# Cross attention of 16 token pairs: exponentials per head straight from the score banks, probabilities turned by the DMA queue and weighed one pair later

**Profile.** The page is one execution under the profiler, slowest core; times in us unless marked ns, Lnnn a source line. Parts: engine busy times, 40 slices in busy tenths (PEclk is TensorE's granted clock), DMA queues, the critical chain, the costliest instruction groups (busy, mean ns, idle before and its releaser), DMA issues.

```text
span 867.4 us, 15796 instructions
## 1 busy us (share of the span) xinstructions
PE 824.8 (95%) x5872; PEld 502.2 (58%) x5872; DVE 735.7 (85%) x1058; ACT 413.2 (48%) x675; POOL 405.2 (47%) x304
## 2 busy tenths in 40 slices
PE   5889999999999999889999999999999999999996
PEld 4577788877777787634444544544544445445443
DVE  7799999999999989977869779699599698796895
ACT  3366564344444444445445365265355454552650
POOL 2320008988888600026536346256265364362471
PEclk9899999999999999999999999999999999999999
DMA  8057430211111000000001001000000010010001
GB/s 282 2 211 251 169 122 27 71 48 48 48 48 48 0 0 2 1 1 1 1 1 48 1 1 50 1 12 36 0 36 12 0 48 0 0 48 0 13 37 49
DMA packets 16546, 38.53 MB, mean 44 GB/s; under 512 B 1665, under 2 KB 2177, under 8 KB 16513
## 3 DMA queue, kind: packets, MB, share of 16 engines
q1 hardware_dynamic: 16512, 38.09, 12.4%
HBM read 29.69 MB, written 8.39 MB: 44 GB/s over the span
## 4 chain that ended last, share of the span: by engine, by line
PE 48%; ACT 3%; DVE 3%; issue 2%; DMA 0%; ACTq 0%; DVEq 0%; SPq 0%
PE R L1095 26%; PE Z L1084 19%; DVE gw L1199 2%; ACT gf L1162 2%; PE SB L1109 2%; ACT sq L1173 1%; PE SB L1076 1%; PE XB L1076 1%; ACT gw L1168 1%; DVE s L1204 1%; PE XB L1117 0%; DMA out<-ob 0%; DVE s L1207 0%; DVE ob L1236 0%; DVE g_st L136 0%
## 5 line engine op out<-in xcount | busy, mean ns | idle before, releaser
L1095 PE MATMUL R<-wt,gw 128*128 128x512 f16 x1024 | 236.6, 379 | 8.5 <-DVE gw L1199 8.5
L1050 POOL TENSOR_TENSOR s<-s,sq 128x512 f32<-128x512 f32 x112 | 159.3, 1422 | 133.4 <-ACT sq L1173 131.3
L1162 ACT ACTIVATE gf<-Z 128x512 f32<-128x512 f32 x128 | 75.7, 591 | 223.3 <-PE Z L1084 223.3
L1199 DVE SCALAR_TENSOR_TENSOR gw<-gf,wsc,gw 128x512 f16<-128x512 f32 x128 | 136.9, 1070 | 44.6 <-ACT gw L1168 44.2
L1095 PEld LDWEIGHTS R<-wt,gw 128*128 128x128 f16 x1024 | 99.6, 98 | 123.4 <-issue 12.5
L1207 DVE TENSOR_TENSOR s<-s,gf 128x512 f32<-128x512 f32 x112 | 150.5, 1344 | 0.0
L1084 PE MATMUL Z<-g_xt,wt 128*128 128x512 f16 x512 | 117.9, 379 | 1.1 <-PEq L562 1.1
L1084 PE MATMUL Z<-g_xt_odd,wt 128*128 128x512 f16 x512 | 117.7, 379 | 0.0
L1168 ACT ACTIVATE gw<-gf,wsc 128x512 f16<-128x512 f32 x128 | 92.5, 722 | 4.4
L681 PE MATMUL psum<-wo,ot 128*128 128x512 f16 x384 | 88.2, 379 | 6.7 <-DVE ot L852 6.7
L196 PE MATMUL psum<-xt,wq 128*128 128x256 f16 x768 | 91.4, 273 | 0.7 <-DVE pr L952 0.7
(11 more groups left out here) (148 smaller groups left out, 1114.1 us busy)
## 6 DMA issues: line engine op xcount, KB each, us to landing
xs<-x SPq DMA_DIRECT2D x16, 512.0 KB, 5.7
wt<-w_ffn SPq DMA_DIRECT2D x8, 1024.0 KB, 5.3
wc<-w_ffn SPq DMA_DIRECT2D x16, 512.0 KB, 3.3
out<-ob SPq DMA_DIRECT2D x32, 256.0 KB, 2.0
wt<-wk_t SPq DMA_DIRECT2D x1, 1024.0 KB, 6.0
wt<-wq_t SPq DMA_DIRECT2D x1, 1024.0 KB, 8.1
wt<-wv_t SPq DMA_DIRECT2D x1, 1024.0 KB, 11.1
wt<-wo_t SPq DMA_DIRECT2D x1, 1024.0 KB, 13.1
```

Of the source, the lines that this page charges most:

```text
L1050: g_.tensor_tensor(s12[:, 1], s12[:, 1], sq[:, h % 4], ALU.add).then_inc(s2_done, 1)
L1095: last = mm(R[tt][:, :], gw[:, a, h, tt * P:(tt + 1) * P], wpr[:, h, :], start=(h == 0 and a == 0), stop=(h == HB - 1 and a == 1))
L1162: a_.activation(gf[:, h % GR], Z[h % NZ][:, :], ACT.Gelu, scale=1.0 / X_SCALE).then_inc(gelu_done, 1)
L1199: v.scalar_tensor_tensor(gw[:, 1, h, :], gf[:, h % GR], wsc[:, h:h + 1], gw[:, 0, h, :], ALU.mult, ALU.subtract).then_inc(gw_ready, 1)
```

**Old kernel.**

| what | value |
|---|---|
| time, median of 3 runs | 870.02 us (868.84 to 870.62) |
| the profiled execution: its time, its span | 869.48 us, 867.4 us |
| TensorE busy | 824.8 us (95%) |
| VectorE busy | 735.7 us (85%) |
| ScalarE busy | 413.2 us (48%) |
| GpSimd busy | 405.2 us (47%) |
| first and last transposition of probabilities starts | 51.4 and 364.1 us |
| first matmul of the feed-forward part | 375.99 us |
| GpSimd, ternary weights, `L612`, `L613`, `L615` | 2876, 2924, 2360 ns each |
| VectorE, `L130`, SBUF to SBUF 128x512 f32 | 1131 ns each |
| a load of 512 KB of weights, issue to landing | 3.3 us |
| mean busy share of the DMA engines, 300 to 350 us | 0.00 |

**Task.**

```python
def layer(x, ctx_1024, ...):        # x 2 x 2048 x 512, ctx_1024 2 x 77 x 512, f32
    h = _layernorm(x)
    q = (h @ w_q.T).reshape(B, 2048, 16, 32)
    k, v = (ctx @ w_k.T, ctx @ w_v.T), each reshaped (B, 77, 16, 32)
    attn = softmax(einsum('bqhd,bkhd->bhqk', q, k) * 32 ** -0.5)
    x = x + tanh(g_xattn[0]) * einsum('bhqk,bkhd->bqhd', attn, v).reshape(B, 2048, 512) @ w_o.T
    h = gelu(_layernorm(x) @ absmean(W_fc).T)           # 512 -> 2048
    return x + tanh(g_ffn[0]) * (layernorm(h, ln_w, ln_b) @ absmean(W_proj).T)
```

**Modification.**

- The shift is left out: for each head ScalarE computes exp(scale * score - scale * maximum) straight from the score banks, the negated, scaled maxima being a bias, in 16 instructions of 77 columns in place of one of 1232. The heads are laid out anew so that none crosses a bank (six in each of two banks, four in the third), and the score banks are handed back in two parts.
- The probabilities are split into f16 halves in SBUF, each by one instruction of 1232 columns, and each half is transposed by a DMA of the SyncE queue (128x1280 f16, 320 KB), four in each pair. TensorE's transpositions of them are gone.
- The order is skewed: turn i makes the scores of pair i, weighs the values of pair i-1 and projects and adds pair i-2. Two more turns drain it.
- The passes over the weights move: absolute sums in eight turns, one a turn (PW = 8 for 4), ternary weights from the ninth pair on, two chunks a turn, written to f16 and without the copies of the thresholds. Bank assignments change.

```diff
+SIDE = 6
+LAST = 2 * SIDE
+
+
+def head_at(t, r):
+
+    return SIDE * (r // 2) + 2 * t + r % 2 if t < DB - 1 else LAST + r
...
+            def score_bank(i, s, k):
+
+                for t in (range(DB - 1) if k < 2 else (DB - 1,)):
+                    h0 = SIDE * k + (2 * t if k < 2 else 0)
+                    n_ = (2 if k < 2 else HPB) * S
+                    c0 = 512 * k + (2 * t * S if k < 2 else 0)
+                    for n, (a, b) in enumerate(QKV_ORDER):
+                        last = nc.tensor.matmul(sc_ps[:, c0:c0 + n_], q[:, a, t, s * P:(s + 1) * P],
+                                                kd[:, b, s, h0 * S:h0 * S + n_], start=(n == 0), stop=(n == 2))
+                return last
+
+            def scores(i, s, first=False):
+
                 nc.tensor.wait_ge(q_ready, 2 * i + 2)
...
+                if not first:
+                    nc.tensor.wait_ge(expd, 2 * (2 * i + s) - 1)
+                score_bank(i, s, 0)
+                score_bank(i, s, 1).then_inc(sc_prod, 1)
+                if not first:
+                    nc.tensor.wait_ge(expd, 2 * (2 * i + s))
+                score_bank(i, s, 2).then_inc(sc_prod, 1)
...
-                pr = sb(run, "pr", [P, 2, NJ * P])
+                pr = sb(run, "pr", [P, 2, HS])
+                ph = sb(run, "ph", [P, 2, 2, NJ * P], f16)
                 mxs = sb(run, "mxs", [P, 2, NH])
+                nb = sb(run, "nb", [P, 2, NH])
                 pt = sb(run, "pt", [P, 2, 2, NJ * P], f16)
...
-                PW = 4
+                PW = 8
...
+                OT_BANKS = (V0, X0)
+                O_BANKS = (V0, T1)
+                Q_BANKS = (X0, V1)
+                X_BANKS = (T0, T1)
+                HEADS = ((0, LAST), (LAST, NH))
...
+                        def turn_p(i, s):
+
+                            sp.wait_ge(ph_hi, 2 * i + s + 1)
+                            if i:
+                                sp.wait_ge(pv_prod, 2 * i + s - 1)
+                            sp.dma_start_transpose(pt[:, s, 0].rearrange("p (j n) -> p j n", j=NJ), ph[:, s, 0]).then_inc(p_turned[s], 16)
+                            sp.wait_ge(ph_lo, 2 * i + s + 1)
+                            sp.dma_start_transpose(pt[:, s, 1].rearrange("p (j n) -> p j n", j=NJ), ph[:, s, 1]).then_inc(p_turned[s], 16)
...
+                        for i in range(NP):
+                            if i + 4 < NP:
+                                sp.wait_ge(x_in, 16 * i + 32)
+                                load_x(i + 4)
+                            turn_p(i, 0)
+                            if i + 2 < PW:
+                                load_sum(i + 2)
+                            if PW < i:
+                                load_chunk(2 * (i - PW))
+                                load_chunk(2 * (i - PW) + 1)
+                            turn_p(i, 1)
...
+                        for i in range(PW, NP):
+                            ternarize(2 * (i - PW))
+                            ternarize(2 * (i - PW) + 1)
+                            if i + 3 < NP:
+                                rstd(i + 3)
+                            elif i + 3 == NP:
+                                group_rstd(0)
+                        group_rstd(1)
...
-                        def transpose_p(i, s, banks, final=False):
-                            pe.wait_ge(expd, 2 * i + s + 1)
-                            for c, (j0, j1) in enumerate(PT_BLOCKS):
...
-                                for j in range(j0, j1):
-                                    last = nc.tensor.transpose(banks[c][:, (j - j0) * P:(j - j0 + 1) * P],
-                                                               pr[:, s, P * j:P * (j + 1)], ident[:])
-                                last.then_inc(pt_prod, 1)
-
                         def weigh_v(i, s):
+                            pe.wait_ge(p_turned[s], 32 * i + 32)
...
+                        def turn(i, before=2, live=True, q_ahead=True, x_next=True, group=None, group_done=None, gammas=False):
+
+                            one, two = before >= 1, before >= 2
+                            if live and one:
+                                scores(i, 0)
+                            if two:
+                                transpose_o(i - 2, 1)
+                                project_o(i - 2, 0)
+                            if one and (live or group_done):
+                                if group_done:
+                                    pe.wait_ge(g_xt_ready, group_done - 1)
+                                else:
+                                    pe.wait_ge(xt_ready, 2 * i + 3)
+                                weigh_v(i - 1, 0)
+                            if two:
+                                if group_done:
+                                    pe.wait_ge(g_xt_ready, group_done)
+                                elif live:
+                                    pe.wait_ge(xt_ready, 2 * i + 4)
+                                else:
+                                    pe.wait_ge(x_done, 2 * i - 4)
+                                project_o(i - 2, 1)
+                            if live:
+                                scores(i, 1)
                             if gammas:
                                 pe.wait_ge(asum_done, 1)
-                                pe.wait_ge(xt_ready, 2 * i + 4)
...
+                                pe.wait_ge(x_done, 2 * i - 3)
+                                mm(V0[:, 0:2], ones[:], asum2[:], start=True, stop=True).then_inc(g_prod, 1)
                             if q_ahead:
...
+                                project_q(i + 1, 0, Q_BANKS[0])
+                            if one and (live or group_done):
+                                if two:
+                                    pe.wait_ge(x_done, 2 * i - 3)
                                 if gammas:
                                     pe.wait_ge(thr_made, 1)
...
+                                transpose_o(i - 1, 0)
+                            if q_ahead:
+                                project_q(i + 1, 1, Q_BANKS[1])
+                            if x_next:
+                                transpose_x(i + 2, 0, X_BANKS[0])
+                            if group is not None:
+                                transpose_group(group, X_BANKS[0])
+                            if two and live:
+                                pe.wait_ge(x_done, 2 * i - 2)
+                            if x_next:
+                                transpose_x(i + 2, 1, X_BANKS[1])
+                            if group is not None:
+                                transpose_group(group + 1, X_BANKS[1])
+                            if one and (live or group_done):
+                                if q_ahead:
+                                    pe.wait_ge(q_ready, 2 * i + 3)
+                                pe.wait_ge(ot_ready, 2 * i - 1)
+                                weigh_v(i - 1, 1)
...
-                        def exp(i, s):
-                            act.wait_ge(shifted, 2 * i + s + 1)
-                            a.activation(pr[:, s, 0:HS], pr[:, s, 0:HS], ACT.Exp, scale=esc[:]).then_inc(expd, 1)
-
-                        def p_high(i, s, banks):
-                            for c, (j0, j1) in enumerate(PT_BLOCKS):
-                                act.wait_ge(pt_prod, 3 * (2 * i + s) + c + 1)
-                                a.mul(pt[:, s, 0, P * j0:P * j1], banks[c][:, 0:P * (j1 - j0)], P_SCALE).then_inc(pt_hi, 1)
+                        def exp(i, s, side):
+                            act.wait_ge(nb_ready, 2 * (2 * i + s) + side + 1)
+                            for h in range(*HEADS[side]):
+                                at = 512 * (h // SIDE) + (h % SIDE) * S
+                                last = a.activation(pr[:, s, h * S:(h + 1) * S], sc_ps[:, at:at + S], ACT.Exp,
+                                                    bias=nb[:, s, h:h + 1], scale=esc[:])
+                            last.then_inc(expd, 1)
+
+                        def p_high(i, s, first=False):
+                            act.wait_ge(expd, 2 * (2 * i + s) + 2)
+                            if not first:
+                                act.wait_ge(p_turned[s], 32 * i)
+                            a.mul(ph[:, s, 0, 0:HS], pr[:, s, :], P_SCALE).then_inc(ph_hi, 1)
...
+                        def turn(i, before=2, live=True, q_ahead=True, x_next=True, group=None, sums=False):
+                            if before >= 2:
+                                o_high(i - 2, 1)
+                            if live:
+                                exp(i, 0, 0)
+                                exp(i, 0, 1)
+                                p_high(i, 0, before == 0)
+                            if sums:
+                                abs_sum(i)
+                            if live:
+                                exp(i, 1, 0)
                             if q_ahead:
+                                q_high(i + 1, 0, Q_BANKS[0])
```

(140 more changed lines are left out.)

241 lines of the change are left out of this document (42 added, 199 removed).

**After the run.** Change in run time: +5.8%.

| | before | after |
|---|---|---|
| time, median | 870.19 us (868.84 to 870.62) | 920.61 us (917.47 to 922.77) |
| ratio | | 1.0579, 95% interval 1.0546 to 1.0613 |
| span of the profiled execution | 867.4 us | 919.4 us |
| first matmul of the feed-forward part | 375.99 us | 427.98 us |

The kernel became slower by 5.8%. The two first matmuls of the feed-forward part lie 51.99 us apart and the spans 52.0 us, so all of it is in the attention.

The account below looks back on a forecast made before the run. The prediction took TensorE and VectorE to bind the attention together. From 870 us it took 25 for 16 pairs at 19.6 us and added 9 for drain and setup, giving 854 us, range 836 to 884.

Parts of the forecast that it names:

- 25 for shorter turns: Attention turns: 1.6 us less a pair, 25 us less in all.
- 9 for drain and setup: Costs to be paid: about 8 us for the drain and 1 us for the longer setup.
- about 2.5 us a pair from TensorE and 2.7 from VectorE: Attention, per pair: transpositions off TensorE save 2.5 us; shift and low parts, less added work, save VectorE about 2.7.
- both bound the kernel before: Attention before the change: TensorE busy 47.35 us of 50 and VectorE 46.63, binding together at full clock.
- The 21.17 us: Attention before the change: one pair's time, 272.07 - 250.90; 16 pairs were put at about 330 us of 870.
- Turns of 19.6 us: Attention after the change: 19.6 us expected a pair, as lists are in order and VectorE waits for the second scores.
- near 18.6 us each: Attention, per pair: where TensorE and VectorE would each come to after their savings of 2.5 and about 2.7 us.
- Bring it to 11 to 15 us, still under the others: ScalarE, per pair: 32 small exponentials, at an estimated 0.2 to 0.3 us each, leave it below TensorE and VectorE.
- The drain was priced at 8 us: End of attention: last pair's probabilities pass split, DMA and two turns with little to overlap, about 8 us.
- The longer setup, priced at 1 us: Setup: the change makes it longer, at a cost of 1 us.
- The strongest way to be slower: SyncE queue: transposing DMAs at 6 us each, four taking 24 us a turn, give about 924 us; slower overall 0.24.
- the 3 us estimated from the 512 KB load: Transposing DMA: a 512 KB load lands in 3.3 us, so 320 KB should take 3 us, four 12 us a turn.

**Why the prediction was wrong.**

The forecast was 854 us with a range of 836 to 884: 870, less 25 for shorter turns, plus 9 for drain and setup. Measured were 920.6, which is 50.4 more than before. The main cause, of the gain that did not come and of the largest part of the miss, is that the change put 32 small exponentials a turn on the chain that closes each turn; with two wide exponentials per tile of tokens in their place, the kernel took 883.0 us in place of 920.6, and its early turns 17.5 us in place of 20.7. But the early turns were no slower than before. The slowdown itself lies in the late turns (25.8 us) and in the drain (26.0). The late turns took 25.0 us because of GpSimd's part of the order: with one of its three instructions per chunk the kernel took 891.1 us, with late turns of 20.4. Of all kernels run after the change, only the one with both eased, the exponentials wide and GpSimd's root ahead of its chunks, was faster than before, 851.7 us.

- That the change takes about 2.5 us a pair from TensorE and 2.7 from VectorE was right. In four early turns before (65.63 to 146.30 us) they were busy 80.62 and 73.94 us, 20.2 and 18.5 a turn; with the exponentials wide they were busy 99.85 and 89.16 of 100 us at turns of 17.7 us, 17.7 and 15.8 a turn. That both bound the kernel before holds for the stretch of the row (47.35 and 46.63 us of 50); in the early turns TensorE alone did.
- The sum started from the wrong turn. The 21.17 us are a turn with GpSimd at work beside VectorE; the first six turns took 20.0 to 20.3 us and the mean was 20.6, so that 16 pairs take 330 us, where 16 times 21.17 would be 339. Turns of 19.6 us would have gained some 15 us, not 25. And the 18.6 us of "near 18.6 us each" are this turn less the savings, idle time included; TensorE's busy time of 20.05 us less 2.5 is 17.5, and 17.7 is what the wide kernel took. These errors are small beside the miss.
- "Bring it to 11 to 15 us, still under the others" was the step that failed. It put the small exponentials at 11 to 15 us of ScalarE's time under the 18.6 us of the others, and so at no cost. That compares sums of busy time, where the dependence decides. Sixteen exponentials of 77 columns took 5.01 us (0.31 us each, where one of 1232 columns had taken 1.32), twice a turn, and in the early turns ScalarE was busy 120.39 us of 144. Its list holds, in this order, the exponentials of s = 0, the high part of P, the exponentials of s = 1 and the high part of the output, which TensorE needs to free a bank before it weighs and makes the next scores. Between the two groups of exponentials the chain also passes VectorE's low part of P and the second maxima. It was 20.15 us long in an early turn of 20.16, 10.2 us of it exponentials. The forecast of 19.6 us a pair came out at 20.45 us over the first nine turns, that of before, so that nothing of the expected gain appeared. The rule of the Trainium skill ("ScalarE: Activation LUTs", Rules for kernel authors), about 0.3 us per ACTIVATE with a bias operand and 0.83 ns per element, gives 0.36 us for 77 elements; the trace differs, with 0.453 us for one alone and 0.31 us back to back.
- The order of GpSimd's list and of the loads was not weighed at all. The change puts the reciprocal root for the next tokens behind two ternary chunks, and the chunk loads behind a transposing DMA. This closed a ring of 24.98 us through GpSimd (17.19 us), VectorE's scaling, its low part of P, the DMA issue and the load, and cost 25.8 us over six turns. With the root put first the kernel took 912.3 us only, as VectorE's scaling then ran beside GpSimd and took 3.27 us for 1.00. With the root first and wide exponentials it took 851.7 us, faster than before. That this is near the time forecast is in part chance: its turns took 17.2 and 19.3 us where 19.6 was expected, and its drain 39.6 where 22 + 8 was. Loads issued ahead of the transposing DMA were not tried.
- The drain was priced at 8 us and cost 26.0. Two turns' worth of other pairs' work is moved behind the first maxima of the last pair: 72 projecting and 132 weighing matmuls run there, 36 and 66 before. TensorE is busy 32.94 us there against 17.89 before, and idle 15.1 us against 4.1; together 26 us. The sum had no term for that work. It would have been given back at the start, where the first turn has no projections, if TensorE set the pace: it was busy 12.30 us of the first 20 in place of 18.30, but the first turn fell only from 19.98 to 18.97 us (14.45 with the wide exponentials). The longer setup, priced at 1 us, cost 0.2. Part of the work in the drain also ran at the lower clock (0.79 on average): the 72 projecting matmuls took 20.87 us and the 36 before 8.27, so that some 4.3 us are the clock's, by estimate. Putting one block of VectorE's statistics later in the drain took 4.9 us off.
- The strongest way to be slower was named as a DMA of 6 us, with 924 us, close to what was measured, and it was not what happened. The transposing DMA landed in 3.4 us, near the 3 us estimated from the 512 KB load. With half of it left out the early turns stayed at 20.7 us, and the 11.4 us that it saved lay mostly in the late turns, where its issue stood ahead of the loads.

How the 50 us split over the causes is not additive: the root's place was worth 8.3 us with small exponentials and 31.3 us with wide ones. What the clock alone cost was not isolated; a hint is that of the eight early turns behind the first, three took 21.2 to 21.4 us and the others 20.1 to 20.3. In one of the long ones the weighing and the scores behind TensorE's wait took 2.04 and 2.65 us at a granted clock of 0.92 over the turn, in one of the short ones 1.34 and 1.77 at 1.00. The size of the first repair comes from a kernel that is not a remedy: an exact kernel with few exponentials (a maximum common to all heads of an instruction) was not tried; the wide runs took one head's maximum for all and divided the exponent by 64.

**What to carry to other kernels.**

Before work is moved to the idle engine, follow its list of instructions once round the loop: an engine at half of its time can still be the path, when the others wait for the last entry of its list. Splitting one wide instruction into sixteen costs per instruction, here 0.31 us for 77 columns. When the order of a queue or of a helper engine is changed, look for who waits for its last entry (a reciprocal root of 0.72 us behind 16.5 us of other work; a load behind a DMA that waits for a late result), and when stages are skewed, count the work moved into the drain unless the engine that does it sets the pace at the start too.

**What the runs showed of the hardware.**

- A DMA that transposes 128x1280 f16 from SBUF to SBUF took 1.34 us of the queue's issue time in the median (1.25 to 2.87 over 64) and landed after 3.4 us (at most 6.4). The packets under 512 B rose from 1665 to 85632. The chunk loads of 512 KB took 4.3 us from issue to landing in place of 3.3, but they are also issued two at once after the change and one by one before; the loads of x, also 512 KB, took 4.1 us in place of 5.7. So the runs don't show that the transposing DMA slows a load.
- VectorE beside GpSimd's work on the ternary weights: two scalings of 128x512 f32 took 3.27 us and 1.00 without, a two-input operation of 1232 columns 3.04 and 1.44.
- The granted clock of TensorE was 1.00 in every stretch of the attention that was read before the change, and 0.94, 0.89 and 0.79 after it in the early turns, the late turns and the drain; with wide exponentials, where TensorE was busy 99.85 us between 100 and 200 us, it was 1.00 again. The weighing of one tile took 2.27 us at a granted clock of 0.50, the 1.2 GHz level, after TensorE had been idle for 3.85 us, and 1.34 us at 1.00, the 2.4 GHz level, after 4.01 us idle. So the length of the last wait alone doesn't tell which level follows.
